# Second tile's two key blocks: probabilities added by GpSimd, ones multiplied with the sum alone, values of the first block as a difference

## What was changed

For tile 1 GpSimd adds, for each of the 4 key heads, the first block's probabilities to the masked second block's. The sums come from the ones times that sum, one block instead of two. The product with the values is written as (v0 - v1) times p0 plus v1 times (p0 + p1), and GpSimd computes v0 - v1 once a batch, after its first select. attend(2) waits for the four additions.

```diff
--- before.py
+++ after.py
@@ -114,6 +114,7 @@
         x_out = sb("x_out", [TILES, DIM])
         ctx_next = sb("ctx_next", [TILES, CTX])
         values = sb("values", [TILES, CTX])
+        v_diff = sb("v_diff", [CTX])
 
 
         q_cos = sb("q_cos", [TILES, DIM])
@@ -201,7 +202,7 @@
             vsum_ready=1, sums_taken=2, norm_step=4, quotient_ready=2, o_lo_ready=2, v_lo_ready=1, u_hi_ready=2, q_lo_ready=2, k_lo_ready=1,
             x1_ready=2, y_step=4, rms_ready=1, var_ready=2, y_ready=2, out_ready=2, route_step=5, sum_step=2,
 
-            biased=1, masked=8, rooted=1, y_rooted=2, u_lo_ready=2)
+            biased=1, masked=8, differed=1, added=4, rooted=1, y_rooted=2, u_lo_ready=2)
         ONCE = ("const_loaded", "trig_loaded", "expand_loaded", "vectors_loaded", "gates_loaded", "w_hi_done",
                 "w_lo_by_pool", "w_lo_by_dve", *(f"w{s}_loaded" for s in range(len(stage))), "q_tables", "k_tables", "gated", "constants", "expand_ready", "fills", *(f"first_keys{g}" for g in range(KV)), "exponents")
         S = {k: sem(k) for k in (*PER, *ONCE)}
@@ -526,14 +527,21 @@
                     if u == 0:
                         wait(pe, "values_loaded", i)
                     if not with_values:
-                        wait(pe, "masked", i, 4 * (t + 1))
-                        wait(pe, "exp_done", i, (4, 12)[t])
+                        if t:
+                            wait(pe, "added", i)
+                        else:
+                            wait(pe, "masked", i, 4)
+                            wait(pe, "exp_done", i, 4)
+                    elif t:
+                        wait(pe, "differed", i)
                     ps = take("pv", u)
-                    for kb in range(t + 1):
+                    first = t if not with_values else 0
+                    for kb in range(first, t + 1):
                         for g in range(KV):
                             pr = probs1[:, g, kb, :] if t else probs0[:, g, :]
-                            l = values[:, kb, g * HD:(g + 1) * HD] if with_values else ones[:, :]
-                            ins = nc.tensor.matmul(ps[g * HD:(g + 1) * HD, :], l, pr, start=(kb == 0),
+                            v = v_diff[:, :] if t and kb == 0 else values[:, kb, :]
+                            l = v[:, g * HD:(g + 1) * HD] if with_values else ones[:, :]
+                            ins = nc.tensor.matmul(ps[g * HD:(g + 1) * HD, :], l, pr, start=(kb == first),
                                                    stop=(kb == t), skip_group_check=True)
                     ins.then_inc(S["pv_done"], 1)
 
@@ -1113,6 +1121,19 @@
                         pool.affine_select(out=block_, in_=block_, compare_op=ALU.is_ge, fill=0.0, base=0,
                                            pattern=[[0, GROUP], [1, P]], channel_multiplier=-1
                                            ).then_inc(S["masked"], 1)
+                        if t:
+
+                            wait(pool, "masked", i, u + 1)
+                            wait(pool, "exp_done", i, 6 + 2 * g)
+                            pool.tensor_tensor(probs1[:, g, 1, :], probs1[:, g, 1, :], probs1[:, g, 0, :], ALU.add
+                                               ).then_inc(S["added"], 1)
+                        if u == 0:
+
+                            if "A" in before:
+                                wait(pool, "pv_done", i - 1)
+                            wait(pool, "values_loaded", i)
+                            pool.tensor_tensor(v_diff[:, :], values[:, 0, :], values[:, 1, :], ALU.subtract
+                                               ).then_inc(S["differed"], 1)
                 if here == "ANX":
                     for c in range(len(stage), len(W_PIECES)):
                         split_lo(pool, c)
```

## The computation

```python
scores = jnp.where(causal, scores, -1e30)
attn = jax.nn.softmax(scores, axis=-1)
out = jnp.einsum('bgnqk,bgkd->bgnqd', attn, v)
...
out = out @ w_out.T
```

## Baseline

| | before |
|---|---|
| median of 3 runs | 493.42 us (493.22 to 494.35) |
| the profiled execution's own time | 493.81 us |
| its span | 492.1 us |
| TensorE busy | 431.2 us (88%) |
| VectorE busy | 389.6 us (79%) |
| ScalarE busy | 153.0 us (31%) |
| GpSimd busy | 119.1 us (24%) |
| mean granted clock of TensorE | 0.989 |

### Its profile

How to read it: one execution, slowest core, us unless ns; L and a number is a source line. 1 busy time by engine, 2 the same in 40 slices (tenths; PEclk the granted TensorE clock), 3 DMA queues, 4 the chain that set the end, 5 groups by cost and what they waited for, 6 DMA issues and landing times. The chain is left out here.

```text
span 492.1 us, 8506 instructions
## 1 busy us (share of the span) xinstructions
PE 431.2 (88%) x2678; PEld 333.8 (68%) x2678; DVE 389.6 (79%) x1129; ACT 153.0 (31%) x295; POOL 119.1 (24%) x128
## 2 busy tenths in 40 slices
PE   0256769999899989999899989998999989899997
PEld 0143238857796579758886679757984889567875
DVE  6979988879896989789996989698987964595062
ACT  0443421371027301460137102640137013610320
POOL 4475652050113112130305012220205020500100
PEclk9999897999999999999999999999999999999999
DMA  6775253012511152104311252105300341000001
GB/s 220 295 175 217 88 131 97 3 55 59 147 52 55 24 130 101 55 0 107 106 44 53 56 129 71 55 3 134 120 3 1 85 131 44 2 2 30 14 1 43
DMA packets 23445, 38.59 MB, mean 78 GB/s; under 512 B 4672, under 2 KB 11968, under 8 KB 23424
## 3 DMA queue, kind: packets, MB, share of 16 engines
q1 hardware_dynamic: 21888, 33.74, 24.7%
q10 hardware_dynamic: 1152, 4.19, 2.2%
q0 software_dynamic: 384, 0.39, 0.4%
HBM read 18.25 MB, written 4.19 MB: 46 GB/s over the span
## 5 line engine op out<-in xcount | busy, mean ns | idle before, releaser
L1113 POOL TENSOR_SCALAR_AFFINE_SELECT probs<-probs 128x512 f32<-128x512 f32 x64 | 53.2, 862 | 129.0 <-ACT probs L689 128.9
L861 DVE CUSTOM_DVE_ANT_0 probs<-bank,const 128x128 f32<-128x128 f32 (+1 forms) x256 | 74.5, 352 | 9.9 <-PE bank L442 8.4
L689 ACT ACTIVATE probs<-bank 128x512 f32<-128x512 f32 x96 | 50.9, 676 | 25.1 <-PE bank L503 25.1
L713 ACT ACTIVATE probs<-bank 128x512 f32<-128x512 f32 x32 | 19.1, 597 | 119.0 <-PE bank L416 119.0
L442 PE MATMUL bank<-k_stack,q_stack 96*128 96x256 f32 x256 | 40.7, 307 | 7.6 <-PEq L438 6.6
L442 PEld LDWEIGHTS bank<-k_stack,q_stack 96*128 96x128 f32 x256 | 37.1, 209 | 9.6 <-PEq L438 7.6
L416 PE MATMUL bank<-yT_hi,w_a_hi 128*128 128x256 f32 x256 | 42.1, 287 | 0.5 <-DVE maxima L861 0.2
L416 PE MATMUL bank<-yT_hi,w_a_lo 128*128 128x256 f32 x256 | 41.5, 285 | 0.0
L416 PE MATMUL bank<-yT_lo,w_a_hi 128*128 128x256 f32 x256 | 41.2, 283 | 0.0
L1122 POOL TENSOR_TENSOR r_rms<-r_rms,minus_half 128x1 f32<-128x1 f32 x16 | 8.8, 548 | 125.2 <-DVE r_rms L972 125.2
L779 ACT CAST yT_hi<-bank 128x512 fp32r<-128x512 f32 x16 | 9.4, 586 | 93.9 <-PE bank L427 93.9
(11 more groups left out here) (129 smaller groups left out, 829.6 us busy)
## 6 DMA issues: line engine op xcount, KB each, us to landing
q_stack<-vecs SPq DMA_DIRECT2D x96, 128.0 KB, 2.3
x_next<-in_x SPq DMA_DIRECT2D x8, 512.0 KB, 3.6
x_res<-in_x SPq DMA_DIRECT2D x8, 512.0 KB, 3.4
out<-x_out SPq DMA_DIRECT2D x16, 256.0 KB, 2.0
k_stack<-roped SPq DMA_DIRECT2D x84, 32.0 KB, 1.9
probs<-in_weights ACTq DMA_DIRECT2D x3, 512.0 KB, 8.6
ctx_next<-in_ctx SPq DMA_DIRECT2D x8, 128.0 KB, 3.3
in_yT<-in_weights ACTq DMA_DIRECT2D x2, 512.0 KB, 6.9
```

The lines of the kernel that those rows point to most:

```text
L689: nc.scalar.activation(to, bank("st", u)[:, :], ACT.Exp).then_inc(S["exp_done"], 1)
L713: nc.scalar.activation(squares[:, 2 * v:2 * v + 2, :], ps, ACT.Square).then_inc(S["squared"], 1)
L861: dve.tensor_tensor_reduce(slot, ps[:, k * SEQ:k * SEQ + keys], mask[:, 2 * P - keys:2 * P], 1.0, LOWEST, ALU.add, ALU.max, maxima[:, t * ...
L1113: pool.affine_select(out=block_, in_=block_, compare_op=ALU.is_ge, fill=0.0, base=0, pattern=[[0, GROUP], [1, P]], channel_multiplier=-1). ...
```

## Timing with the edit

The edit cost 7.3% of the run time.

The changed kernel takes 529.45 us (528.83 to 530.77, 4 runs) against 493.59 us for the kernel before on the same chip: the ratio is 1.0728, 95% interval 1.0704 to 1.0752. It is 7.3% slower, 35.9 us.

What follows compares the result with a forecast made beforehand. The prediction took TensorE, 88% busy, to bound the kernel. It summed 3.8 + 0.3 + 0.7 - 0.9 = 3.9 us a batch, times 8 batches = 31 us, less about 2 us: 522 us, range 511 to 533.

Steps and rivals of the forecast that it cites:

- the length of GpSimd's chain: Second tile's selects and additions on GpSimd: three additions between and behind the selects put 3.8 us behind 269.86 us, plus waits.
- the whole loss arises on TensorE's path: At the second tile's ones TensorE already waits for GpSimd; nearly all of the 3.9 us a batch was to land there.
- TensorE bounds the kernel: Whole kernel: TensorE, 88% busy, sets the time, and at the second tile's ones it already waits 0.77 us for GpSimd.
- VectorE has nothing else to give TensorE in this gap: TensorE's wait before the second tile's ones: nearly all of the added GpSimd time lands on TensorE's path.
- The change saves at most 0.96 us a batch on TensorE: Second tile's ones: 4 of 8 matmuls go; the 8 take 1.92 us; counted as 0.9 us in the sum.
- 3.8 us more behind the last select, 0.3 us of waits and 0.7 us of overlap: GpSimd's work before the second tile's ones: three additions, waits between them and mutual hold-up with VectorE, added per batch.
- The 0.1 us for each wait of an addition for its select: GpSimd's chain of selects and additions: each wait between them costs about 0.1 us, 0.3 us a batch in the sum.
- the idle gap: GpSimd's idle 2.18 us before the three selects, into which the first addition of about 1.25 us was to fit.
- More overlap should add 0.5 to 1 us: GpSimd beside VectorE: they hold each other up, a select taking 0.63 us alone and up to 1.60 us; counted as 0.7 us.
- About 2 us taken off, for slack behind the gap and in the first batch: Whole-kernel total: about 2 us less than the batches' 31 us, as the first batch also waits for weights.

## Looking back

### Why the time was right and its reason only in part

The prediction said 522 us in a range of 511 to 533 us; 529.45 us was measured. Direction and range were right, and so was the length of GpSimd's chain. That the whole loss arises on TensorE's path, with nothing lost on VectorE's, was wrong.

**The main cause.** GpSimd's additions hold up VectorE's additions and multiplications that have both inputs in SBUF, and VectorE's list sets the length of a batch of the kernel before. In the changed kernel VectorE's sum for the adapter (line 901 of before) ends 3.34 us later in the batch than before. From there VectorE waits 0.57 and 0.47 us for TensorE, where it waited for nothing before: together 4.38 us, and the batch is 4.36 us longer (58.12 against 53.76 us). With four such additions a batch run on constants beside the kernel before, and no engine waiting for them, the kernel took 515.95 us, 21.8 us more; the sum came 3.09 us later and the batch was 3.10 us longer. The Trainium skill, SBUF — State Buffer, section "Who interferes with whom", says that a VectorE instruction with two SBUF inputs contends with a GpSimd instruction that reads SBUF, over a port pair that is an exclusive lock, and that one with at most one SBUF input, outside the 2-port modes, does not. The traces agree: four multiplications take 5.20 us beside the additions and 2.48 us when their second input comes from PSUM, and the additions then take 1.27 to 1.30 us instead of up to 2.1 us.

**The second cause.** TensorE's path is as late in the changed kernel. Its wait for GpSimd grew from 0.77 to 5.43 us and the products behind it from 3.57 to 4.58 us, so they end 5.67 us later in the batch. TensorE had 1.37 us of waiting for VectorE further on in that batch, which absorbs a part: 4.30 us are left, about what the batch is longer. Over the span this wait fell from 12.7 to 3.7 us. So VectorE's delay and TensorE's run side by side, and to remove one of them alone brings back only a part of the 35.9 us.

**"TensorE bounds the kernel".** This was read from its 88% of busy time and from its 0.77 us of waiting for the last select, and it is a step that failed. Leaving out the four ones matmuls with nothing in their place took 494.03 us against 494.12 us. TensorE waits 12.7 us over the span of the kernel before for VectorE's scratch, some 15 us behind these products in each batch (line 427), while VectorE runs from line 892 to line 975 without waiting for TensorE. Both signs were in the trace. With VectorE's instructions for the adapter 0.96 us a batch faster, their second input in PSUM, the kernel before took 487.64 us against 494.43 us.

**"VectorE has nothing else to give TensorE in this gap".** It empties the bank into which TensorE writes next (line 911). With the additions on constants, TensorE waited 2.66 us for that line in a batch.

**"The change saves at most 0.96 us a batch on TensorE".** The saving of time is 0 for the reason above. In the changed kernel it doesn't even show on TensorE: after 5.43 us of waiting the granted clock is 0.58 over the products, close to the lower of the two levels (1.2 of 2.4 GHz), and 24 instructions take 4.58 us where 32 took 3.57 us. With TensorE kept busy on other matmuls in that wait, in seven of the eight batches, they took 2.71 us and the kernel 521.45 us. So the fallen clock costs some 8 us of the 35.9 us. The Trainium skill, TensorE: Matmul & The Clock Gate, Part 1, says that the array drops to 1.2 GHz when it is idle and rises with activity; the rows agree, 1.00 before the wait, 0.58 behind it, 1.00 again from 296.39 us on.

**"3.8 us more behind the last select, 0.3 us of waits and 0.7 us of overlap".** The size was right: the last addition ends 4.77 us later in the batch than the last select did, against 4.8 us forecast. The 0.1 us for each wait of an addition for its select was an estimate; 0.16 us was measured. The first addition did fit into the idle gap (the next select starts 5.17 us into the batch in both kernels). What was wrong is to take this delay as the only one. With TensorE kept busy in the wait, the products started just as late and the batch was longer by VectorE's delay alone, 3.40 us against 3.39 us. With additions of 32 columns, which shorten the wait and the hold-up together, the kernel took 494.05 us, so the steps around the additions cost nothing that can be measured.

**"More overlap should add 0.5 to 1 us".** The mutual hold-up was named and seen in the rows, but counted only for what it does to GpSimd. What it does to VectorE, 3.3 us a batch, was put at nothing.

**What the wait is worth by itself.** With VectorE's sum taking an input from PSUM, so that nothing is held up there, the changed kernel took 508.85 us: 14.4 us above the kernel before without that edit, and 21.2 us above the kernel before with it (487.64 us), of which 1.5 us stand before the first select of the profiled executions. So the wait of TensorE, with what the clock loses in some batches, is a cost of its own where VectorE is on time; in the changed kernel it runs beside VectorE's delay. The hold-up and the wait, 21.8 us and 21.2 us when each acts alone, don't add up to 43 us but to 35.9 us.

**About 2 us taken off, for slack behind the gap and in the first batch.** The first batch does lose less: 3.55 us from its first select to the next batch's, against 4.4 us in the middle ones. There GpSimd's last splits of weights, which stand behind the additions, end at 71.30 us instead of 67.22 us. That this delay is the reason in that batch wasn't tested by itself. The slack behind the gap was sized too small: it was 1.37 us in the batch read here, 12.7 us over the span.

The sum came near the time with some luck. On TensorE's path it counted 0.9 us a batch as saved where the low clock cost 1.0 us more, and it left out most of the 1.4 us of slack that takes a part of the loss away; these two errors cancel in part. VectorE's delay, which it left out altogether, came out, with the two short waits for TensorE, at the same size as what was left on TensorE's path (4.38 and 4.30 us).

### What to carry to other kernels

Before moving work to an engine with idle time, look at which engine runs without waits up to the next handover, not at the highest busy share: here TensorE at 88% had slack, and VectorE at 79% had none between the adapter's multiplications and the scratch that TensorE waits for (lines 892 to 975). The sign is one row, a wait of TensorE for VectorE later in the same batch (1.37 us). A GpSimd addition that reads SBUF held up VectorE's instructions that have both inputs in SBUF, so it can be paid for a second time there, also when nobody waits for its result (21.8 us here). And a reduction of matmuls behind a new wait of some microseconds can be lost to the clock: here 24 instructions behind a wait of 5.43 us took 4.58 us, and 32 behind 0.77 us took 3.57 us.

### What the runs showed of the hardware that was not expected

- GpSimd's selects, which have one input, had already held up VectorE before the change: with one input from PSUM, VectorE's additions of 1024, 512 and 256 columns took 1.22, 0.69 and 0.42 us instead of 1.54, 1.00 and 0.73 us, and the kernel before took 487.64 us instead of 494.43 us. Another instruction of 512 columns with both inputs in SBUF (line 831) takes 0.68 us at its median, so PSUM isn't the faster source by itself.
- An instruction that is held up counts as busy: VectorE's busy time rose by 28 us at an unchanged number of instructions. A rise of the mean duration at unchanged shape (686 to 1276 ns for the four multiplications) is the sign to look for.
- After a wait of the same length the clock falls in one batch and not in the next. In the changed kernel with the PSUM input, eight instructions with ones took 1.93 us behind a wait of 3.16 us in one batch, which lasted 55.52 us, and 1.07 us behind 3.17 us in the next, which lasted 54.64 us. With additions of 32 columns the clock fell in one of five batches behind a wait of only 1.93 us (1.32 and then 1.96 us for eight instructions each).
